# Routed experts of the first layer: loop written out, b2 added at the evacuation, three load semaphores per slot

## The edit

The loops of the four engines are written out over the 21 tiles with constant semaphore values. Rows, up weights (W1 and b1) and down weights (W2 and b2) of a slot have a semaphore each: the transpose waits for rows, the up product for up weights, the down product for down weights. Rows and up weights of tile i + 3 are asked for when the up product of tile i and its ReLU on ScalarE are done, down weights when the output of tile i is copied out. b1 has six slots. b2 is loaded to all 128 partitions and added by VectorE as it moves the output out of PSUM; the product with b2 is gone.

```diff
@@ -660,15 +660,17 @@
         who = m.sb("c_who", [S, NT], I32)
         w1 = m.sb("c_w1", [128, U, DK, FF])
         w2 = m.sb("c_w2", [128, U, FT, D])
-        b1 = m.sb("c_b1", [128, U, FT])
-        b2 = m.sb("c_b2", [1, U, D])
+        b1 = m.sb("c_b1", [128, 2 * U, FT])
+        b2 = m.sb("c_b2", [128, U, D])
         xt_rows = m.sb("c_xt_rows", [MT, U, D])
         xt = m.sb("c_xt", [128, U, DK, MT])
         ht = m.sb("c_ht", [128, U, FT, MT])
         y = m.sb("c_y", [MT, U, D])
         s = m.sems("c", "logits rows zero zeroed rank thr tno before0 before ones ident0 ident mx eq eqr first oh dif ex se gate cnt"
                    " cum more tiles start base pos pos2 pos3 slotf slot past whof who scattered xt xt_sb h0 h1 ha hv y y_sb")
-        loaded = [m.sem(f"c_loaded{u}") for u in range(U)]
+        got_up = [m.sem(f"c_got_up{u}") for u in range(U)]
+        got_rows = [m.sem(f"c_got_rows{u}") for u in range(U)]
+        got_down = [m.sem(f"c_got_down{u}") for u in range(U)]
         stored = [m.sem(f"c_stored{u}") for u in range(U)]
 
         with nc.Block() as block:
@@ -681,39 +683,38 @@
                 sp.dma_start(xs.rearrange("(n p) d -> p n d", p=MT), zero[:, :].unsqueeze(1).broadcast_to([MT, NT, D])).then_inc(s["zeroed"], 16)
                 sp.wait_ge(s["who"], 1)
 
-                def load_rows(i, u):
-                    sp.dma_start(xt_rows[:, u, :], xs[bass.ds(i * MT, MT), :]).then_inc(loaded[u], 16)
-
-                def load_weights(i, u):
-                    e = sp.value_load(who[0:1, bass.ds(i, 1)], min_val=0, max_val=E - 1)
-                    sp.dma_start(w1[:, u, :, :], a["L0_ffn_W1"][e].rearrange("(k p) f -> p k f", p=128)).then_inc(loaded[u], 16)
-                    sp.dma_start(b1[:, u, :], a["L0_ffn_b1_cols"][e]).then_inc(loaded[u], 16)
-                    sp.dma_start(b2[:, u, :], a["L0_ffn_b2"][bass.ds(e, 1), :]).then_inc(loaded[u], 16)
-                    sp.dma_start(w2[:, u, :, :], a["L0_ffn_W2"][e].rearrange("(f p) d -> p f d", p=128)).then_inc(loaded[u], 16)
-
-                def store(i, u):
-                    sp.dma_start(ys[bass.ds(i * MT, MT), :], y[:, u, :]).then_inc(stored[u], 16)
-
+                def load_rows(i):
+                    sp.dma_start(xt_rows[:, i % U, :], xs[i * MT:(i + 1) * MT, :]).then_inc(got_rows[i % U], 16)
+
+                def load_up(i):
+                    e = sp.value_load(who[0:1, i:i + 1], min_val=0, max_val=E - 1)
+                    sp.dma_start(w1[:, i % U, :, :], a["L0_ffn_W1"][e].rearrange("(k p) f -> p k f", p=128)).then_inc(got_up[i % U], 16)
+                    sp.dma_start(b1[:, i % (2 * U), :], a["L0_ffn_b1_cols"][e]).then_inc(got_up[i % U], 16)
+
+                def load_down(i):
+                    e = sp.value_load(who[0:1, i:i + 1], min_val=0, max_val=E - 1)
+                    sp.dma_start(w2[:, i % U, :, :], a["L0_ffn_W2"][e].rearrange("(f p) d -> p f d", p=128)).then_inc(got_down[i % U], 16)
+                    sp.dma_start(b2[:, i % U, :], a["L0_ffn_b2"][bass.ds(e, 1), :].broadcast_to([128, D])).then_inc(got_down[i % U], 16)
+
+                for i in range(U):
+                    load_up(i)
+                    load_down(i)
+                sp.wait_ge(s["scattered"], 16 * B)
+                for i in range(U):
+                    load_rows(i)
+                for i in range(-1, NT):
+                    if i + 1 + U < NT:
+                        sp.wait_ge(s["h1"], i + 2)
+                        sp.wait_ge(s["ha"], i + 2)
+                        load_rows(i + 1 + U)
+                        load_up(i + 1 + U)
+                    if i >= 0:
+                        sp.wait_ge(s["y_sb"], i + 1)
+                        sp.dma_start(ys[i * MT:(i + 1) * MT, :], y[:, i % U, :]).then_inc(stored[i % U], 16)
+                        if i + U < NT:
+                            load_down(i + U)
                 for u in range(U):
-                    sp.sem_inc(stored[u], 16)
-                for u in range(U):
-                    load_weights(u, u)
-                sp.wait_ge(s["scattered"], 16 * B)
-                for u in range(U):
-                    load_rows(u, u)
-                with sp.Fori(0, N - 1) as it:
-                    done = turns(sp, it, U, ahead=1)
-                    for u in range(U):
-
-                        sp.wait_ge(s["y_sb"], done[u])
-                        store(it * U + u, u)
-                        load_rows(it * U + U + u, u)
-                        load_weights(it * U + U + u, u)
-                for u in range(U):
-                    sp.wait_ge(s["y_sb"], N * U + u + 1)
-                    store((N - 1) * U + u, u)
-                for u in range(U):
-                    sp.wait_ge(stored[u], 16 * (N + 1))
+                    sp.wait_ge(stored[u], 16 * N)
 
             @block.gpsimd
             def _(pool):
@@ -747,56 +748,57 @@
                 pe.wait_ge(s["pos"], 1)
                 pe.wait_ge(s["cum"], B + 1)
 
-                with pe.Fori(0, N) as it:
-                    n = turns(pe, it, U)
-                    ld = pe.snap((it + 1) * 80)
-
-                    def hidden(u):
-                        pe.wait_ge(loaded[u], ld)
-                        pe.wait_ge(s["y_sb"], n[u])
+                def hidden(i):
+                    u = i % U
+                    pe.wait_ge(got_rows[u], 16 * (i // U + 1))
+                    if i >= U:
+                        pe.wait_ge(s["y_sb"], i - U + 1)
+                    for k in range(DK):
+                        mm = nc.tensor.transpose(ps[:, 2 * u, k * MT:(k + 1) * MT], xt_rows[:, u, k * 128:(k + 1) * 128], ident[:, :])
+                    mm.then_inc(s["xt"], 1)
+
+                def up(i):
+                    u = i % U
+                    pe.wait_ge(got_up[u], 32 * (i // U + 1))
+                    pe.wait_ge(s["xt_sb"], i + 1)
+                    for f in range(FT):
+                        bank, col = 2 * u + f // 4, f % 4 * MT
                         for k in range(DK):
-                            mm = nc.tensor.transpose(ps[:, 2 * u, k * MT:(k + 1) * MT], xt_rows[:, u, k * 128:(k + 1) * 128], ident[:, :])
-                        mm.then_inc(s["xt"], 1)
-
-                    def up(u):
-                        pe.wait_ge(s["xt_sb"], n[u])
-                        for f in range(FT):
-                            bank, col = 2 * u + f // 4, f % 4 * MT
-                            for k in range(DK):
-                                mm = nc.tensor.matmul(ps[:, bank, col:col + MT], w1[:, u, k, f * 128:(f + 1) * 128], xt[:, u, k, :],
-                                                      start=k == 0, stop=k == DK - 1)
-                            if f % 4 == 3:
-                                mm.then_inc(s["h0" if f < 4 else "h1"], 1)
-
-                    def down(u):
-                        pe.wait_ge(s["ha"], n[u])
-                        pe.wait_ge(s["hv"], n[u])
-                        for f in range(FT):
-                            nc.tensor.matmul(ps[:, 2 * u, 0:D], ht[:, u, f, :], w2[:, u, f, :], start=f == 0, stop=False)
-                        nc.tensor.matmul(ps[:, 2 * u, 0:D], ones[0:1, :], b2[:, u, :], start=False, stop=True).then_inc(s["y"], 1)
-
-                    hidden(0)
-                    for u in range(U):
-                        up(u)
-                        if u + 1 < U:
-                            hidden(u + 1)
-                        if u:
-                            down(u - 1)
-                    down(U - 1)
+                            mm = nc.tensor.matmul(ps[:, bank, col:col + MT], w1[:, u, k, f * 128:(f + 1) * 128], xt[:, u, k, :],
+                                                  start=k == 0, stop=k == DK - 1)
+                        if f % 4 == 3:
+                            mm.then_inc(s["h0" if f < 4 else "h1"], 1)
+
+                def down(i):
+                    u = i % U
+                    pe.wait_ge(got_down[u], 32 * (i // U + 1))
+                    pe.wait_ge(s["ha"], i + 1)
+                    pe.wait_ge(s["hv"], i + 1)
+                    for f in range(FT):
+                        mm = nc.tensor.matmul(ps[:, 2 * u, 0:D], ht[:, u, f, :], w2[:, u, f, :], start=f == 0, stop=f == FT - 1)
+                    mm.then_inc(s["y"], 1)
+
+                hidden(0)
+                for i in range(NT):
+                    up(i)
+                    if i + 1 < NT:
+                        hidden(i + 1)
+                    if i:
+                        down(i - 1)
+                down(NT - 1)
 
             @block.scalar
             def _(act):
                 act.wait_ge(s["dif"], 1)
                 nc.scalar.activation(ex[:, :, :], dif[:, :, :], ACT.Exp).then_inc(s["ex"], 1)
-                with act.Fori(0, N) as it:
-                    n = turns(act, it, U)
-                    for u in range(U):
-                        act.wait_ge(s["xt"], n[u])
```

(52 more changed lines are left out.)

## The program it belongs to

```python
# L0_ffn: D = 256, F = 1024, E = 8
idx = jnp.argmax(router_probs, axis=-1)
onehot = jax.nn.one_hot(idx, E, dtype=xt.dtype)
xn = (xt - mu) * jax.lax.rsqrt(var + LN_EPS) * ln_g + ln_b
h = jnp.einsum('te,td,edf->tf', onehot, xn, W1) + b1[idx]
h = jax.nn.relu(h)
y = jnp.einsum('te,tf,efd->td', onehot, h, W2) + b2[idx]
y = y * gates
```

## The kernel as it stood

| | before |
|---|---|
| median of 3 runs | 1968.61 us (1965.08 to 1970.71) |
| the profiled execution | 1978.35 us, span 1976.6 us |
| mean granted TensorE clock | 0.866 |
| TensorE busy | 1558.4 us, 79% |
| VectorE busy | 932.3 us, 47% |
| ScalarE busy | 685.4 us, 35% |
| moved by DMA | 238.34 MB, 121 GB/s over the span |

### Profiler output for the unedited kernel

One profiled execution on the slowest core, in us unless ns is written; L12 is line 12 of the kernel. 1 busy time (PEld: TensorE's weight loads), 2 busy tenths in 40 slices (PEclk: granted clock), 3 DMA queues, 4 the chain that ended last, 5 costly groups with the idle time before them and its releaser, 6 DMA issues. The chain is left out here.

```text
span 1976.6 us, 28672 instructions
## 1 busy us (share of the span) xinstructions
PE 1558.4 (79%) x9832; PEld 1123.0 (57%) x9832; DVE 932.3 (47%) x2480; ACT 685.4 (35%) x2089; POOL 624.8 (32%) x606
## 2 busy tenths in 40 slices
PE   4527761988926677665989999999889999999997
PEld 3316651877825566542555555555566667776664
DVE  5633441111128999952776777767712221111242
ACT  3213220111104555551666566656622111111110
POOL 0001233000048877741444444434530500001500
PEclk7667875999957878766898999989979999999998
DMA  2133418567520000005776667666752104440100
GB/s 62 46 103 112 136 50 267 197 234 259 177 81 8 15 13 11 8 10 160 227 208 179 193 198 203 199 185 193 237 163 85 46 11 135 150 150 29 47 16 19
DMA packets 188892, 238.34 MB, mean 121 GB/s; under 512 B 30130, under 2 KB 176050, under 8 KB 188268
## 3 DMA queue, kind: packets, MB, share of 16 engines
q1 hardware_dynamic: 179820, 226.56, 37.7%
q0 software_dynamic: 8960, 10.35, 1.8%
HBM read 170.02 MB, written 69.82 MB: 121 GB/s over the span
## 5 line engine op out<-in xcount | busy, mean ns | idle before, releaser
L1518 POOL TENSOR_TENSOR f_sc<-f_sc,f_mask 112x1500 f32<-112x1500 f32 x64 | 199.0, 3110 | 304.7 <-DVE f_sc L1793 304.7
L1702 ACT ACTIVATE f_sc<-f_sc,f_nmax 112x375 f32<-112x375 f32 x256 | 153.8, 604 | 7.0 <-DVE f_nmax L1801 7.0
L1609 PEld LDWEIGHTS ps<-f_ident,f_sc 112*125 112x125 f32 x768 | 97.3, 194 | 83.0 <-issue 64.9
L2288 DVE TENSOR_TENSOR g_h<-ps,g_sil 128x448 f32<-128x448 f32 x64 | 40.0, 625 | 206.0 <-ACT g_sil L2161 205.9
L1609 PE MATMUL ps<-f_ident,f_sc 112*125 112x112 f32 x768 | 120.3, 295 | 13.9 <-ACT f_sc L1702 7.1
L1793 DVE TENSOR_TENSOR f_sc<-ps,f_rel_in 112x750 f32<-112x750 f32 x128 | 115.5, 933 | 32.8 <-PE ps L1554 32.5
L1801 DVE CUSTOM_DVE_ANT_0 f_sc<-f_sc,ps 112x375 f32<-112x375 f32 x256 | 122.8, 536 | 0.0
L2161 ACT ACTIVATE g_sil<-ps 128x448 f32<-128x448 f32 x64 | 34.8, 544 | 249.1 <-PE ps L2056 249.1
L1022 POOL TENSOR_TENSOR d_rel<-d_coef,d_rp 112x448 f32<-112x448 f32 x128 | 119.5, 953 | 5.3 <-DVE d_rp L1343 5.3
L1695 ACT ACTIVATE f_pt<-ps 125x448 f32<-125x448 f32 x192 | 96.3, 534 | 71.2 <-PE ps L1609 70.8
L2056 PE MATMUL ps<-xt,sg 128*128 128x448 f32 x256 | 108.5, 547 | 0.9 <-ACT g_yd L2177 0.6
(11 more groups left out here) (370 smaller groups left out, 3208.1 us busy)
## 6 DMA issues: line engine op xcount, KB each, us to landing
c_w<-in_L_ffn_W SPq DMA_DIRECT2D x42, 1024.0 KB
rel<-f_rel_out SPq DMA_DIRECT2D x64, 658.0 KB, 4.3
f_rel_in<-rel SPq DMA_DIRECT2D x64, 656.2 KB, 5.9
g_rg<-in_L_ffn_rg SPq DMA_DIRECT2D x8, 1024.0 KB, 11.4
g_ru<-in_L_ffn_ru SPq DMA_DIRECT2D x8, 1024.0 KB, 12.7
g_rd<-in_L_ffn_rd SPq DMA_DIRECT2D x8, 1024.0 KB, 10.8
b_ct<-in_ctx_T SPq DMA_DIRECT2D x16, 375.0 KB
b_cr<-in_ctx SPq DMA_DIRECT2D x16, 375.0 KB
```

The source lines that it names most:

```text
L1518: nc.gpsimd.tensor_tensor(part, part, mask[:, n % 2, :].unsqueeze(1).broadcast_to([S, 4, C]), ALU.mult).then_inc(s["mul"], 1)
L1609: mm = nc.tensor.transpose(ps[0:CP, t, r * S:(r + 1) * S], sc[:, 4 * g + r, c * CP:(c + 1) * CP], ident[:, :])
L1702: op = nc.scalar.activation(sc[:, h, :], sc[:, h, :], ACT.Exp, bias=nmax[:, h:h + 1], scale=-1.0, accum_out=rsum[:, b % 2, head:head + 1])
```

## A guess before measuring

The prediction took TensorE to bound the stage. Weight waits 15.6, turn's edge 6, b2 product 13.0 and slow up products 9.7 sum to 44 us; less 3 us for DMA and code, it forecast 1927 us, range 1918 to 1946.

## Measured

Run time went down by 2.5%.

| | before | after |
|---|---|---|
| median | 1966.84 us (4 runs, 1964.07 to 1970.71) | 1920.12 us (4 runs, 1915.23 to 1928.09) |
| ratio to before | | 0.9746, 95% interval 0.9715 to 0.9778 |
| the profiled execution, span | 1978.35 us, 1976.6 us | 1928.09 us, 1926.3 us |
| tile part of the stage (first transpose to the end of the last output copy) | 338.57 to 545.82, 207.25 us | 341.05 to 498.20, 157.15 us |
| first load of the stage to first transpose | 40.66 us | 42.95 us |

The kernel is faster. The median lies in the lower end of the forecast range; the ratio times the median of before gives 1916.9 us, just under that range. The tile part lost 50.1 us, its start came 2.3 us later, and 1966.84 - 50.1 + 2.3 = 1919.0 is the measured time within 1.1 us.

A forecast was written before the change was run, and what follows sets the result against it.

The forecast's parts named there:

- 3 us for the DMA: Taken off the gain: DMA at 7.2 us a tile against TensorE's 7.8 is tight, with straight-line code fetched beside it.
- the b2 product: On TensorE, from its start to the next up product 0.62 us; removing it 21 times saves 13.0 us.
- the turn's edge: Between turns of three tiles, the uncovered copy of transposed rows goes: some 6 of 6.6 us saved.
- waits for weights: Once a turn a transpose waits for its tile's whole weight set; sooner requests and waiting for rows only save 15.6 us.
- TensorE sets the pace: In this stage TensorE, busy 178.25 of 200 us against 0.62 for DMA, was taken as the limit.
- the slow product behind them: Up product after a weight wait takes 5.46 instead of 3.84 us; 1.62 us in about six turns, 9.7 us saved.

## Afterwards

### Why the prediction came out right in direction and short in size

The change made the kernel 2.5% faster (ratio 0.9746, interval 0.9715 to 0.9778), from 1966.84 to 1920.12 us, and all of it lies in the tiles of the first layer's experts: from the first transpose to the last output copy they took 207.25 us and take 157.15 us. The forecast was 1927 us, a gain of 44 us less 3 us for the DMA. The steps that failed are two terms of that sum: the b2 product and the uncovered copies at the turn's edge were put at 19 us together and measured 25.7 us.

**The main cause.** The loads set the length of a turn, through the one semaphore of a slot: the transpose of a tile needs only its rows, but waited for five loads, the last of them W2. With nothing but that semaphore split in three, in the old loop with the old order and the old moment of asking, the tiles took 182.9 us, 24.3 less: the 15.6 us of waits for weights went, and the granted clock, 0.96 in the window from 400 to 440 us, became 1.00. Two more parts count: without the b2 product 16.0 us, and without the uncovered copies of a turn 9.7 us, each measured by putting it back into the changed kernel. 24.3 + 16.0 + 9.7 is 50.0 us, of the measured 207.25 - 157.15 = 50.1. The three were measured in different kernels, and the earlier request has no term in this sum: it is what keeps the loads from coming too late once the tiles are that short.

**"TensorE sets the pace."** This reading of the kernel before failed, though it cost the forecast little, as the change takes the waits away. TensorE was busy 178 of 200 us, and the prediction read from that that whatever leaves TensorE leaves the time. In the kernel before, with b2 added by VectorE and all else left, TensorE had a product less in each tile, and the kernel became slower (1.0034, interval 1.0012 to 1.0055): the waits for weights rose from 15.6 to 33.2 us. The turn was a ring: output copied out, slot asked for anew, weights landed, transpose. In one turn of it the part up to the first output copy took 0.56 us less, and the loads from there to the transpose 0.83 us more; b2 on 128 partitions is also 127 KB a tile more to load, which may explain most of that. How long a turn takes with the product gone and the loads unchanged was not measured. In the changed kernel the step holds: TensorE was busy 40.00 of 40 us.

**The waits for weights and the slow product behind them, 15.6 + 9.7 us.** The sum came out: 25.3 us foreseen, 24.3 us measured with the split alone. Of its parts, the slow products were taken for each of about six waits; in the trace five of the seven waits have one behind them, 8.0 us in all. Behind the wait of 2.43 us the granted clock was 0.51 from 374.40 to 377.20 us, the lower of its two levels, and behind another of 2.18 us it stayed at 1.00. The prediction gave the earlier request and the split as one cause. They are two: in the loop, at 8.6 us a tile, the split did it alone; at the 7.25 us a tile of the changed kernel the early request is needed as well, since with the late one the tiles took 173.2 us.

The Trainium skill, DMA: Bandwidth & Descriptors, Rules for kernel authors, says to issue a DMA early, compute, and wait on its semaphore late. The runs agree with that rule: waiting late was worth 24.3 us and issuing early 16.0 us here.

**The b2 product, 0.62 us a tile or 13.0 us.** Mis-sized: 16.0 us measured, 0.82 us in each steady tile (8.07 against 7.25 us). The distance from its start to the next product left out what it does to its neighbours: with it the weight loads of TensorE stood still twice for 0.33 us, and the up product's weights were no longer loaded 0.22 us ahead.

**The turn's edge, 6 us.** Mis-sized: with the order of a turn put back the tiles took 9.7 us more. The step counted only the waiting for ScalarE's copy, 6.6 us. With the old order 0.94 us lie between the start of a transpose and its up product, of which 0.56 us are that wait; with the copy covered 0.22 us lie between the transpose and the next product. The up product behind it also takes 3.81 us in place of 3.73. That is 0.80 us, twice in each turn of three tiles, and a turn took 23.34 us in place of 21.75.

**3 us for the DMA and the code.** About right in size by luck, for the loss lies in another place. No tile waited: TensorE was busy 40.00 of 40 us while the DMA engines were busy for 1.01 of it with 343 GB/s, close to the 345 GB/s that the prediction estimated for full DMA engines. But the first transpose came 2.3 us later after the stage's first load (42.95 against 40.66 us). Kernels that load b2 to 128 partitions had 42.5 to 42.95 us there and those that load one row 40.7 to 41.7 us: putting the single row back into the changed kernel took 1.3 us off, so that the spread load of b2 explains more than half of it; what makes the rest was not tried.

The Trainium skill, DMA: Bandwidth & Descriptors, Specifications, gives about 358 GB/s as the limit of HBM for one core. Two windows of 40 us of the changed kernel stay below it with 343 and 348 GB/s, but single slices of 1.25 us of the kernel before reach 426 GB/s, so this case does not show it as a ceiling.

**The sum.** Foreseen 15.6 + 9.7 + 13.0 + 6 - 3 = 41.3 us; by the runs 24.3 + 16.0 + 9.7 - 2.3 = 47.7 us. Of the 6.4 us between them the b2 product makes 3.0, the turn's edge 3.7 and the later start 0.7, and the waits take 1.0 back. Over the whole tile part a tile takes 157.15 / 21 = 7.48 us, where 7.8 were forecast; 7.25 us is the pace once the first tiles are past.

### What to carry to other kernels

An engine that is busy for nine tenths can still be waiting for a ring of loads: look at the DMA engines in slices of a microsecond, and if they stand still in each turn, price no saving of compute before that ring is cut, since alone it may buy nothing (here 1.0034, with a larger b2 to load beside it). Give each load the semaphore of its own first user, ask for it when the buffer's last reader is done, and check both again at the new pace, as the same late request cost nothing at 8.6 us a tile and 16 us at 7.25. Price a small product by putting it back into a full stream: from start to start it showed 0.62 us, and it cost 0.82.

### What the runs showed of the hardware beyond what was expected

TensorE and the DMA engines ran full side by side: 343 to 348 GB/s into and out of the core's memory, and not one gap in TensorE's products in the windows from 400 to 480 us. Straight-line code of 21 tiles was fetched beside that without a wait that shows; over the whole execution the queue of instructions carried 70 packets in place of 63. Of the seven waits for weights in the kernel before, from 1.2 to 2.9 us long, five were followed by an up product of 5.29 to 5.47 us, in the first 2.7 to 2.9 us of which the granted clock averaged 0.50 to 0.74; behind the other two, of 2.18 and 1.18 us, it stayed at 1.00 and the product was not slow.
